# TensorE's expert loop in the attention stage, written out as twelve bodies

## The diff under test

The loop instruction of TensorE's program becomes a loop of the Python program that writes the kernel: the two calls of `tile_steps` are emitted twelve times, with e a number. In each copy the values that the waits compare with are constants, where they were computed from the loop register. The conditions in `tile_steps` (`one_more`, `two_more`, `late`) come out as they did, since the tiles run from 3 to 26 of 32. The matmuls, their operands and their order stay, and so do the other engines' programs.

```diff
             pe.wait_ge(ar_sb, 1)
             tile_steps(1, True, 0, merge_b=(0, 0, 16))
             tile_steps(2, False, 1, merge_b=(1, 1, 16))
-            with pe.Fori(0, NE) as e:
+            for e in range(NE):
                 i = 2 * e + 3
                 tile_steps(i, True, 3 * e + 3, merge_a=(3 * e + 2, 0, 16 * e + 32), merge_b=(3 * e + 3, 1, 16 * e + 32))
                 tile_steps(i + 1, False, 3 * e + 4, merge_b=(3 * e + 4, 2, 16 * e + 16))
```

## What the kernel has to compute

```python
# x: (64, 64, 256); 16 categories, 4 languages, 16 heads of 16, 12 experts, top 2
x = x + _L0_attn_ref(_L0_cond_ref(x, itok_B_0_15, weight, bias), Wq, ..., rezero)
x = x + _L0_ffn_ref(_L0_cond2_ref(x, itok_B_0_3, lora_A, lora_B, lang_embed), Ws1, ..., br)

# cond:  einsum('bsi,bij->bsj', x, weight[ids]) + bias[ids]
# attn:  Q, K, V by lora_linear; softmax(QK/4 + alibi) V; lora_linear; x + rezero * out
# cond2: (x @ A[lang].T) @ B[lang].T + lang_embed[lang]          (rank 16)
# ffn:   geglu(xf @ Ws1 + bs1) @ Ws2 + bs2
#        + the two experts chosen by top_k((xf @ Wr + br) / 1.5), weighted by their softmax
```

## The kernel as it stood

| | |
|---|---|
| time, median of 3 | 844.94 us (844.64 to 846.51) |
| profiled execution | 845.6 us, span 843.5 us |
| PE busy | 811.8 us (96%), 9371 matmuls |
| DVE / ACT / POOL busy | 546.8 (65%) / 282.0 (33%) / 406.1 (48%) us |
| mean granted clock of TensorE | 0.992 |
| instruction queues q8 and q14 | 0.38 MB in 23 packets, 0.16 MB in 19 |

### Profiler output for the unedited kernel

One profiled execution on the slowest core, in us unless ns is written; L12 is line 12 of the kernel. 1 busy time (PEld: TensorE's weight loads), 2 busy tenths in 40 slices (PEclk: granted clock), 3 DMA queues, 4 the chain that ended last, 5 costly groups with the idle time before them and its releaser, 6 DMA issues. The chain is left out here.

```text
span 843.5 us, 27449 instructions
## 1 busy us (share of the span) xinstructions
PE 811.8 (96%) x9371; PEld 675.0 (80%) x9372; DVE 546.8 (65%) x1231; ACT 282.0 (33%) x783; POOL 406.1 (48%) x511
## 2 busy tenths in 40 slices
PE   6899999999999999979999999999999999999995
PEld 5778888888888888856777888888888888888884
DVE  2586666666666667758887567676676666666662
ACT  0333333333333333433332333232323333332330
POOL 2133333444334444210101277777777777777762
PEclk9999999999999999999999999999999999999998
DMA  9445555555555553103863323222232323232222
GB/s 277 130 137 173 171 161 156 157 167 156 160 168 154 153 158 90 46 2 139 251 209 125 125 34 39 35 35 37 33 39 32 39 33 39 33 38 34 35 34 25
DMA packets 49004, 85.59 MB, mean 101 GB/s; under 512 B 7266, under 2 KB 27554, under 8 KB 48834
## 3 DMA queue, kind: packets, MB, share of 16 engines
q1 hardware_dynamic: 33634, 68.76, 26.2%
q0 software_dynamic: 13888, 15.13, 13.4%
q10 hardware_dynamic: 1440, 1.16, 0.5%
HBM read 68.48 MB, written 16.55 MB: 101 GB/s over the span
## 5 line engine op out<-in xcount | busy, mean ns | idle before, releaser
L1429 PE MATMUL ps<-arena,stage 128*128 x900 | 206.6, 379 | 0.0
L1429 PEld LDWEIGHTS ps<-arena,stage 128*128 128x128 f32 x900 | 165.3, 190 | 19.4
L480 POOL DMA_INDIRECT out_dram<-stage,to_row x75 | 120.6, 1608 | 74.9 <-DVE stage L1040 63.4
L636 ACT ACTIVATE stage<-ps 128x384 f32<-128x384 f32 x150 | 65.4, 488 | 241.6 <-PE ps L1416 241.6
L1416 PE MATMUL ps<-token_rows,token_rows_T 64*128 64x128 f32 x1800 | 129.2, 272 | 0.0
L1416 PEld LDWEIGHTS ps<-token_rows,token_rows_T 64*128 64x128 f32 x1800 | 118.8, 189 | 1.7
L472 POOL DMA_INDIRECT token_rows<-gated_rows,from_row x75 | 75.0, 1000 | 64.6 <-DVE to_row L923 42.0
L388 POOL TENSOR_TENSOR arena<-arena 128x256 f32<-128x256 f32 x32 | 23.3, 729 | 148.7 <-DVE arena L764 148.7
L1014 DVE COPY token_rows<-ps 128x128 f32<-128x128 f32 x75 | 21.8, 291 | 109.6 <-PE ps L1398 109.6
L1024 DVE TENSOR_TENSOR stage<-ps,stage 128x384 f32<-128x384 f32 x150 | 75.8, 547 | 1.8 <-ACT stage L636 1.8
L735 DVE TENSOR_REDUCE arena<-ps 128x16 f32<-128x1024 f32 x32 | 39.2, 1224 | 49.4 <-PE ps L1167 49.2
(11 more groups left out here) (170 smaller groups left out, 1482.1 us busy)
## 6 DMA issues: line engine op xcount, KB each, us to landing
stage<-in_we_dram SPq DMA_DIRECT2D x36, 512.0 KB, 4.2
arena<-in_cond_w_dram SPq DMA_DIRECT2D x64, 256.0 KB, 2.9
arena<-in_we_dram SPq DMA_DIRECT2D x12, 768.0 KB, 4.9
arena<-in_x_both_dram SPq DMA_DIRECT2D x32, 256.0 KB, 2.6
arena<-in_L_cond_bias_dram SPq DMA_DIRECT2D x64, 64.0 KB, 2.7
out_dram<-arena SPq DMA_DIRECT2D x32, 128.0 KB, 1.7
be_bc<-in_be_rows_dram SPq DMA_DIRECT2D x13, 192.0 KB, 2.7
gated_rows<-token_rows POOLq DMA_DIRECT2D x2, 1152.0 KB, 10.2
```

Source lines behind the costliest of these rows:

```text
L480: pool.indirect_dma_start(out_rows, bass.IndirectOffsetOnAxis(to_row[:, t:t + 1], 0), y_sb[t % YR], None, compute_op=ALU.add).then_inc(d_a ...
L636: nc.scalar.activation(g_sb[hf].rearrange("p (j n) -> p j n", n=P), first_out[1][:, :, hf, :], ACT.Gelu).then_inc(g_ok, 1)
L1429: last = mm(ps[:, 4 + s % 2, 0:D], actT_sb[s % 2][:, hf, j * P:(j + 1) * P], arena[:, ds(e * E2 + (NJ * hf + j) * D, D)], start=(hf == 0 a ...
```

## A guess before measuring

TensorE was taken to bound the attention stage. Twelve jumps at about 0.32 us gave 3.8 us, less some for returning waits: 844.9 minus 3.6 gives 841.3 us, range 839.3 to 845.2.

## On the chip

The edit hardly moved the run time (-0.36%).

The changed kernel takes 842.21 us (median of 8, 841.45 to 844.02), the kernel before 845.19 us over as many runs (844.64 to 846.51): a ratio of 0.9964, 95% interval [0.9953, 0.9975]. That is 3.0 us less. The profiled execution has a span of 840.9 us, against 843.5 us.

The account below looks back on a forecast made before the run.

Parts of the forecast that it names:

- The bound: Attention stage, 69 to 316 us: TensorE busy 244.41 of 247 us, other engines wait for it, so the end moves along.
- The price of a jump: From last merge group to first score matmul: 0.89 us at the seam, 0.57 in mid-body, so about 0.32 us each.
- The count: Attention stage's expert loop: closes eleven times, yet twelve jumps were charged, 3.8 us in all.
- The allowance: Attention stage: some taken off for small VectorE and ScalarE waits returning once TensorE runs earlier; 3.8 became 3.6 us.
- The register arithmetic: TensorE's waits in the loop body: dropping their register arithmetic counts as nothing, since it shows no gap.
- Code loading, the way to the other side: Eleven more attention bodies to load; stalls of 0.6 us each would lose 7 us, giving 848 us; slower 0.15.

## Looking back

### Why the prediction was right

**Main cause.** The change takes away eleven jumps back in TensorE's instruction stream, each of which left the engine without work for about 0.33 us, in a stage where it otherwise idles for 0.68 of 244 us. From the scores of the first tile to those of the last the stage fell from 334.91 to 331.23 us: 3.68 over eleven jumps is 0.335 us each. Written out, but with an empty loop passed twice between the experts, the kernel took 846.53 us, and the step from the last merge group to the scores 0.92 to 0.99 us at the eleven seams, against 0.57 without a jump; with the jumps halved it took 844.33 us, and the stage 332.82. With the loop kept and its jump moved behind long matmuls the stage took 331.23 us too, so that the cost belongs to the jump at this place.

**The bound.** The prediction said that TensorE bounds the attention stage and that the other engines wait for it. In what it meant for the time this held: the idle time at the seams went away, and none of it came back as another wait, as those on VectorE at L1161 (1.9 us) and on ScalarE at L1175 (3.4 us) are the same before and after. It isn't the whole truth. In every second tile of the loop TensorE waits for ScalarE too, though its idle time doesn't show it. Waits of the weight loads from 69 to 313 us, in the kernel before:

```profile
PEld ps L1175 <- ACT arena L544: 5.1, 11, 0.5
```

In these tiles the transposes start 0.05 us behind the end of ScalarE's exponentials and 1.09 us behind the start of the group ahead of them, against 0.88 in the others. The row is the same after the change. The exponentials follow from TensorE's scores of the same tile, so that what is saved ahead of the scores is kept.

**The price of a jump.** The prediction read 0.32 us from starts of matmuls (0.89 us from the last merge group to the scores at the seam, against 0.57 in the body), where the waits gave only 1.9 us in eleven pieces, 0.17 each. To go by starts was right: the end of a matmul is modelled, and a part of the gap is counted as busy. This made the difference between a forecast of 1.9 us saved and one of 3.8. But it read one seam of eleven, and there it had luck. At the ten others the same step is 0.81 to 0.82 us, which would have given 0.24 us a jump and 2.6 us for eleven; the rest lies in the score matmuls, which take 0.42 to 0.49 us there in place of 0.32. Up to the group behind the scores the eleven seams are 0.29 to 0.37 us longer than the body, 3.6 us together, and this agrees with the 3.68 us of the stage.

**The count.** The prediction itself said that the loop closes eleven times, and then multiplied by twelve and had 3.8 us. There are eleven jumps back; the twelfth branch falls through, and where each expert had a loop of one pass (the time was 841.65 us) such a branch showed 0.04 us at most. With eleven, the same price gives 3.5 to 3.7 us.

**The allowance.** The prediction took 0.2 us off for waits that come back. None came back in the stage. The stage alone would give 845.19 - 3.68 = 841.5 us, and the forecast was 841.3. The median of 842.21 us is 0.7 above what the stage gives, but the interval of the ratio (841.2 to 843.1 us) holds both. Executions differ by such amounts outside the stage: the first scores lay between 24.89 and 26.50 us in the profiled ones, and in the kernel with half the jumps and in that with registers kept, the last matmul group starts 468.05 us behind the last scores, against 466.92 us before. There the granted clock of 360 to 400 us is 0.96, where it is 1.00 in the others.

**The register arithmetic.** It was counted as nothing. With all twelve bodies in a row and every wait still compared with a value worked out from a register, the kernel took 840.91 us, and the stage 331.24 us. So it was nothing.

**Code loading, the way to the other side.** Eleven more bodies had to be brought in. The instruction queue q8 moved this before the change

```profile
q8 instruction: 23, 0.38, 0.2%
```

and this after it (packets, MB, share of 16 engines):

```profile
q8 instruction: 54, 0.88, 0.4%
```

The added 0.50 MB is 45 KB a body, and no gap named "issue" came with it, at a DMA share of 0.55. The same rows say that the loop did not load its body again in each pass: the kernel before moves 0.38 MB with twelve passes, and that with two experts in a body 0.43 MB. So what a jump cost was not a transfer. The Trainium skill, "Runtime: NRT & Kernel Launch", section "Instruction fetch mechanics", gives TensorE an instruction memory of 128 KiB, filled in blocks of 16 KiB, and says that a taken branch whose target isn't in the current window of two pages forces a fetch before execution goes on. A body of 45 KB fits into 128 KiB, but not into two such blocks; the trace decides for the first, as the body stayed at hand over twelve passes, with 0.38 MB against 0.88. The same section calls the cost of crossing from block to block mostly hidden, and the trace agrees, with no gap over eleven more bodies.

**What the prediction did not see: where the jump stands decides what it costs.** It spoke of the 0.32 us as the price of a jump, and did not ask what covers one. At the old seam the jump stands behind the short matmuls of the merge, sixteen in 0.65 us, and costs 0.33 us. With the same loop, its seam moved behind the four long matmuls of the output projection (1.04 us), ten jumps cost nothing: the kernel took 840.95 us, and the stage 331.23 us. No wait for another engine hid them, as what the matmuls behind the moved seam wait for was ready 1.41 us before. The likely reason is that work is still queued while long matmuls run and that the short ones leave none. No row shows how much is queued, and the matmuls behind the jump changed with those ahead of it, so this reason is argued and not shown. What is shown is that the change's whole gain could be had with the loop kept.

### What to carry to other kernels

A loop's jump back left TensorE without work for about 0.33 us at one place and for no time at another: try the seam behind long matmuls before writing the loop out. To size such a gap, compare the starts of the same pair of groups at the seam and away from it; the idle time in the waits showed only half of it. Take a pair that reaches one or two groups past the seam, and do it at more than one seam: the nearest pair gave 0.32 us at the first seam here and 0.24 at the ten others, where the loss was 0.29 to 0.37. Count the jumps that are taken, one fewer than the passes.

### What the runs showed of the hardware

- A taken jump back on TensorE cost 0.32 to 0.34 us on average behind short matmuls, over a body of one or of two experts, and no more than 0.38 us over a few instructions with a second branch that fell through; behind four matmuls of together 1.04 us it cost nothing. An increment and a branch that falls through cost 0.04 us at most. The Trainium skill, "Advanced Engine Details and Errata", section "Control Flow Timing", states about 108 ns for a compare-and-branch. What shows at the matmuls is only the part that queued work didn't cover, so the 0.04 us doesn't speak against that figure; the 0.33 us for the end of a loop that jumps back is three times as much, and there the measurement decides.
- A hint instruction for the jump did not shorten it (1.62 to 1.65 us from the merge to the group behind the scores, against 1.59 to 1.67) and brought stalls of 1.20 and 2.98 us at the loop's two ends. The first was made up by a shorter wait; the second, with a granted clock of 0.56 in the 7 us behind it, cost 5.67 us. The kernel took 851.97 us.
- Straight code at nearly 16 matmuls per us (3829 in 244 us) ran with no gap for instructions over the stretch of the former loop, at a DMA share of 0.55.
